# Class step between two passes: ScalarE zeroes the padded tiles, one group instead of two is loaded in it

### What does this kernel compute?

```python
# layer 0, cut to what matters
q, k, v = split(cond_out @ W_qkv)                  # 16 heads of 16
sim = (normalised(g) * normalised(q[:, REG:])).sum(-1).mean(-1)
sim = (sim - sim.min()) / (sim.max() - sim.min())  # min and max over all positions
pos = sim > 0.9                                    # the class of each position
logits = einsum(q * scale, k)
x_pos, x_neg = masked_attn(pos), masked_attn(~pos) # keys: 5 registers and one class
out = where(pos, x_pos, x_neg)                     # registers: mean of both
x = x + out @ W_proj + b_proj
# layer 1: a recurrence over the positions and a router with 8 experts
```

### Which lines change?

The class step keeps its arithmetic. The four padded tiles are zeroed by ScalarE copies of a zero column, in place of four GpSimd memsets, and the tiles of group 0 come first. SyncE loads values and inputs of group 0 without waiting for the zeroes, then `q_pad` and `k_pad` of group 0 alone, and no longer waits at its end for these loads. The loads of group 1, its mask rows and the two stores of mask rows to DRAM are issued by SyncE at the start of the masked pass. Several semaphores, here and in the first function, are merged into one with higher counts.

```diff
-        sp.wait_ge(pad_zero, 4)
         sp.wait_ge(qkv_kept, 80 * (PAIRS // 2))
-        for u in range(2):
-            cols = slice(u * GT, (u + 1) * GT)
-            for h in range(4):
-                r = slice(32 * h, 32 * h + HD1)
-                sp.dma_start(q[u][r], queries[h][0:HD1, :, cols]).then_inc(qk_loaded[u], 16)
-                sp.dma_start(k[u][r, :, h % 2], keys[h][0:HD1, :, cols]).then_inc(qk_loaded[u], 16)
-            values, inputs = group_rows(t, fv_d, u)
-            for a in range(2):
-                sp.dma_start(v[u][64 * a:64 * a + 64].rearrange("p j s w -> p (j s) w"), values).then_inc(room["v_loaded"][u], 16)
-            sp.dma_start(xrow[u][:], inputs).then_inc(room["x_loaded"][u], 16)
-        for u in range(2):
-            sp.wait_ge(rows_out, u + 1)
-            for r in range(2):
-                sp.dma_start(q[u][HD1 + r::32], first(r, u).unsqueeze(1).broadcast_to([1, 16, GT])).then_inc(qk_loaded[u], 16)
-        sp.wait_ge(rows_out, 3)
-        sp.dma_start(class_rows(fq_d), rowsT[0:64].unsqueeze(1).broadcast_to([64, H1, P])).then_inc(room["rows_stored"], 16)
-        for u in range(2):
-            sp.wait_ge(qk_loaded[u], 16 * 14)
+        values, inputs = group_rows(t, fv_d, 0)
+        for a in range(2):
+            sp.dma_start(v[0][64 * a:64 * a + 64].rearrange("p j s w -> p (j s) w"), values).then_inc(room["v_loaded"][0], 16)
+        sp.dma_start(xrow[0][:], inputs).then_inc(room["x_loaded"][0], 16)
+        sp.wait_ge(pad_zero, 2)
+        for h in range(4):
+            r = slice(32 * h, 32 * h + HD1)
+            sp.dma_start(q[0][r], queries[h][0:HD1, :, 0:GT]).then_inc(qk_loaded[0], 16)
+            sp.dma_start(k[0][r, :, h % 2], keys[h][0:HD1, :, 0:GT]).then_inc(qk_loaded[0], 16)
+        sp.wait_ge(rows_out, 1)
+        for r in range(2):
+            sp.dma_start(q[0][HD1 + r::32], class_first(rows4, r, 0).unsqueeze(1).broadcast_to([1, 16, GT])).then_inc(qk_loaded[0], 16)
...
     @block.scalar
     def _(act):
         act.activation(root[:], sims[:, PAIRS - 2:, H1:2 * H1], ACT.Sqrt).then_inc(rooted, 1)
-        act.wait_ge(pad_zero, 4)
+        act.wait_ge(nought_set, 1)
         for u in range(2):
-            act.wait_ge(rows_out, u + 1)
-            for r in range(2):
-                for a in range(2):
-                    act.dma_start(k[u][32 * a + HD1 + r::64, :, a],
-                                  first(2 + r, u).unsqueeze(1).broadcast_to([1, 8, GT])).then_inc(qk_loaded[u], 16)
-        act.wait_ge(rows_out, 3)
-        act.dma_start(class_rows(fk_d), rowsT[64:128].unsqueeze(1).broadcast_to([64, H1, P])).then_inc(room["rows_stored"], 16)
+            act.copy(q[u][:].rearrange("p t n -> p (t n)"), nought[:].broadcast_to([P, 4 * GT])).then_inc(pad_zero, 1)
+            act.copy(k[u][:].rearrange("p t a n -> p (t a n)"), nought[:].broadcast_to([P, 8 * GT])).then_inc(pad_zero, 1)
+        act.wait_ge(pad_zero, 2)
+        act.wait_ge(rows_out, 1)
+        for r in range(2):
+            for a in range(2):
+                act.dma_start(k[0][32 * a + HD1 + r::64, :, a],
+                              class_first(rows4, 2 + r, 0).unsqueeze(1).broadcast_to([1, 8, GT])).then_inc(qk_loaded[0], 16)

     @block.gpsimd
     def _(pool):
-        for tile in (*q, *k):
-            pool.memset(tile[:], 0.0).then_inc(pad_zero, 1)
...
# masked_pass, SyncE, ahead of its first wait
+        queries, keys = (x.rearrange("(t h) r n -> h r t n", h=4) for x in (fq_d, fk_d))
+        cols = slice(GT, 2 * GT)
+        for h in range(4):
+            r = slice(32 * h, 32 * h + HD1)
+            sp.dma_start(q[1][r], queries[h][0:HD1, :, cols]).then_inc(qk_loaded[1], 16)
+            sp.dma_start(k[1][r, :, h % 2], keys[h][0:HD1, :, cols]).then_inc(qk_loaded[1], 16)
+        for r in range(2):
+            sp.dma_start(q[1][HD1 + r::32], class_first(rows4, r, 1).unsqueeze(1).broadcast_to([1, 16, GT])).then_inc(qk_loaded[1], 16)
+            for a in range(2):
+                sp.dma_start(k[1][32 * a + HD1 + r::64, :, a],
+                             class_first(rows4, 2 + r, 1).unsqueeze(1).broadcast_to([1, 8, GT])).then_inc(qk_loaded[1], 16)
+        load_vx(1, 0, 1)
+        for n, table in enumerate((fq_d, fk_d)):
+            sp.dma_start(table[:, HD1:AUG].rearrange("h r (j n) -> (r j) h n", n=P),
+                         rowsT[64 * n:64 * n + 64].unsqueeze(1).broadcast_to([64, H1, P])).then_inc(S["rows_stored"], 16)
         sp.wait_ge(S["rows_stored"], 32)
```

More of the change, by code:

```diff
@@ L225, in star_pass @@
             "p_key_loaded", "p_wv_loaded", "p_wo_loaded", "p_rest_loaded"))
-        condT_ps, condT_done, ak_ps, av_ps, av_done, avw_ps, avw_done = (sem(s, n) for n in (
-            "p_condT_ps", "p_condT_done", "p_ak_ps", "p_av_ps", "p_av_done", "p_avw_ps", "p_avw_done"))
+        cond_ps, condT_done, av_done, avw_done = (sem(s, n) for n in ("p_cond_ps", "p_condT_done", "p_av_done", "p_avw_done"))
         hi_done, g_step, g_root = (sem(s, n) for n in ("p_hi_done", "p_g_step", "p_g_root"))
@@ L261, in _ @@
                 m = pe.transpose(pst[:, 0, k * B:(k + 1) * B], cond[:, k * P:(k + 1) * P], ident[0:B, 0:B])
-            m.then_inc(condT_ps, 1)
+            m.then_inc(cond_ps, 1)
             pe.wait_ge(condT_done, 1)
-            for w, out, ready in ((wk, psa[:, 0], ak_ps), (wv, psa[:, 1], av_ps)):
+            for w, out in ((wk, psa[:, 0]), (wv, psa[:, 1])):
                 if w is wv:
@@ L270, in _ @@
                                       start=(k == 0), stop=(k == KT - 1))
-                m.then_inc(ready, 1)
+                m.then_inc(cond_ps, 1)
             pe.wait_ge(av_done, 1)
@@ L280, in _ @@
                                   wo[64 * a:64 * a + 64, n], start=True, stop=True)
-                m.then_inc(avw_ps, 1)
+                m.then_inc(cond_ps, 1)
         @block.vector
@@ L289, in _ @@
             dve.wait_ge(key_loaded, 64)
-            dve.wait_ge(condT_ps, 1)
+            dve.wait_ge(cond_ps, 1)
             dve.tensor_copy(condT[:].rearrange("p k b -> p (k b)"), pst[:, 0, 0:KT * B]).then_inc(condT_done, 1)
-            dve.wait_ge(ak_ps, 1)
+            dve.wait_ge(cond_ps, 2)
             dve.tensor_tensor(akT[:], psa[:, 0].rearrange("p (m b) -> p m b", b=B), bc(bk[:], [P, HT, B]), ALU.add)
-            dve.wait_ge(av_ps, 1)
+            dve.wait_ge(cond_ps, 3)
             dve.tensor_tensor(avT[:], psa[:, 1].rearrange("p (m b) -> p m b", b=B), bc(bv[:], [P, HT, B]),
@@ L299, in _ @@
             for n in range(H0 // 2):
-                dve.wait_ge(avw_ps, n + 1)
+                dve.wait_ge(cond_ps, n + 4)
                 dve.tensor_copy(avw_rows[:, 2 * n:2 * n + 2], psv[:, 2 * (n % 2):2 * (n % 2) + 2, 0:D]).then_inc(avw_done, 1)
@@ L870, in masked_room @@
     room.update({n: sbuf(c, n, shape) for n, shape in (
-        ("rq", [P, 4, 2, 32]), ("rq_one", [P, 1]), ("wp", [P, KT, D]), ("bp", [P, D]), ("class_rowsT", [P, P]))})
+        ("rq", [P, 4, 2, 32]), ("rq_one", [P, 1]), ("wp", [P, KT, D]), ("bp", [P, D]), ("class_rowsT", [P, P]), ("class_first", [4, 4 * P]))})
     room.update({n: [sem(c, f"m_{n}{u}") for u in range(2)] for n in ("qk_loaded", "v_loaded", "x_loaded")})
@@ L893, in classes @@
     rows = sbuf(c, "class_rows", [P, 4, PAIRS])
-    rows4 = sbuf(c, "class_first", [4, 4 * P])
-    rowsT = room["class_rowsT"]
+    nought = sbuf(c, "nought", [P, 1])
+    rows4, rowsT = room["class_first"], room["class_rowsT"]
     q, k, v, xrow, rq, rq_one = (room[n] for n in ("q_pad", "k_pad", "v_half", "mxrow", "rq", "rq_one"))
@@ L900, in classes @@
     ps_f = c.enter_context(nc.psum_tensor("cls_f", [P, 512], F32))
-    rooted, ext_done, extT_ps, end_set, end_ps, rows_done, rows_ps, rows_out, pad_zero = (sem(c, "c_" + n) for n in (
-        "rooted", "ext_done", "extT_ps", "end_set", "end_ps", "rows_done", "rows_ps", "rows_out", "pad_zero"))
+    rooted, ends_done, turned, rows_out, pad_zero, nought_set = (sem(c, "c_" + n) for n in (
+        "rooted", "ends_done", "turned", "rows_out", "pad_zero", "nought_set"))
     step = sem(c, "c_step")
     block = c.enter_context(nc.Block())
[L906 to L910, removed]
     @block.sync
@@ L965, in _ @@
     def _(pe):
[L966 to L972, removed]
+        pe.wait_ge(ends_done, 1)
+        pe.transpose(ps_s[0:2, 0:P], ext[:], ident).then_inc(turned, 1)
+        pe.wait_ge(ends_done, 2)
+        pe.matmul(ps_s[:, P:P + 2], ones2[:], endrow[:], start=True, stop=True).then_inc(turned, 1)
+        pe.wait_ge(ends_done, 3)
         for u in range(2):
@@ L976, in _ @@
                 m = pe.transpose(bank[0:4, j * P:(j + 1) * P], rows[:, :, 2 * u + j], ident)
-            m.then_inc(rows_ps, 1)
-        pe.transpose(ps_t[:, 0:P], rows[:].rearrange("p r j -> p (r j)"), ident).then_inc(rows_ps, 1)
+            m.then_inc(turned, 1)
+        pe.transpose(ps_t[:, 0:P], rows[:].rearrange("p r j -> p (r j)"), ident).then_inc(turned, 1)
     @block.vector
@@ L989, in then @@
```

(17 more changed lines are left out.)

### Where does the old version spend its time?

The page is one execution under the profiler, slowest core; times in us unless marked ns, Lnnn a source line. Parts: engine busy times, 40 slices in busy tenths (PEclk is TensorE's granted clock), DMA queues, the critical chain, the costliest instruction groups (busy, mean ns, idle before and its releaser), DMA issues. The chain is left out here.

```text
span 1362.3 us, 42799 instructions
## 1 busy us (share of the span) xinstructions
PE 1240.4 (91%) x17154; PEld 1148.9 (84%) x17154; DVE 784.0 (58%) x1513; ACT 482.5 (35%) x1012; POOL 253.4 (19%) x513
## 2 busy tenths in 40 slices
PE   6599999999999999835899999869999999799997
PEld 4599999999999999734677777669999999798997
DVE  3666666666666666443466666454444443457775
ACT  2133333333333333412344444322222222254553
POOL 0021121221111111112122222160000000024442
PEclk9799999999999999877799999879999999898999
DMA  5201111111111110043555454191111111325550
GB/s 177 49 16 39 42 39 34 33 33 33 33 33 33 33 33 26 28 92 93 132 123 120 102 118 108 41 208 24 27 28 31 31 31 32 117 77 157 170 175 20
DMA packets 96081, 94.50 MB, mean 69 GB/s; under 512 B 21746, under 2 KB 90611, under 8 KB 95824
## 3 DMA queue, kind: packets, MB, share of 16 engines
q1 hardware_dynamic: 92208, 85.81, 24.6%
q0 software_dynamic: 2688, 7.17, 1.8%
q10 hardware_dynamic: 1120, 0.59, 0.2%
HBM read 63.96 MB, written 30.15 MB: 69 GB/s over the span
## 5 line engine op out<-in xcount | busy, mean ns | idle before, releaser
L840 POOL TENSOR_TENSOR pkey<-prob,sm 128x256 f32<-128x256 f32 x128 | 75.2, 614 | 424.0 <-DVE sm L658 424.0
L1592 ACT ACTIVATE fk<-ph,rb 128x64 f32<-128x64 f32 x128 | 34.5, 314 | 173.6 <-PE ph L1499 173.3
L1357 ACT COPY mprobT<-mps 128x512 f32<-128x512 f32 x64 | 37.4, 585 | 125.4 <-PE mps L1200 125.4
L1633 DVE TENSOR_SCALAR fk<-pm,ob 128x256 f32<-128x256 f32 x112 | 49.1, 479 | 47.4 <-PE pm L1516 47.4
L1514 PE MATMUL pm<-h_hi,ew_lo 128*128 128x256 f32 x224 | 66.1, 295 | 8.5 <-DVE h_lo L1638 8.5
L760 ACT ACTIVATE prob<-prob 128x528 f32<-128x528 f32 x64 | 42.6, 665 | 82.0 <-DVE prob L651 82.0
L1499 PEld LDWEIGHTS ph<-fk,wh 128*128 128x128 f32 x512 | 65.7, 197 | 6.0 <-ACT fk L1592 5.1
L1499 PE MATMUL ph<-fk,wh 128*128 128x64 f32 x512 | 66.7, 275 | 4.4 <-ACT fk L1592 4.4
L1142 POOL TENSOR_TENSOR rq<-q_pad,rq_one 16x40 f32<-16x40 f32 x128 | 32.1, 250 | 194.7 <-PE mps L1183 159.5
L1540 PE MATMUL py<-w_hi,hid_lo 128*128 128x256 f32 x224 | 66.6, 298 | 0.0
L1325 DVE TENSOR_TENSOR x<-mps,xb 128x256 f32<-128x256 f32 x32 | 13.6, 425 | 88.7 <-PE mps L1257 81.4
(11 more groups left out here) (340 smaller groups left out, 4306.8 us busy)
## 6 DMA issues: line engine op xcount, KB each, us to landing
fk<-in_L_ffn_w SPq DMA_DIRECT2D x16, 1024.0 KB, 7.6
v_half<-fv_d SPq DMA_DIRECT2D x32, 272.0 KB, 4.3
fv_d<-x1T SPq DMA_DIRECT2D x16, 272.0 KB
xrow<-in_x SPq DMA_DIRECT2D x16, 256.0 KB, 2.6
fq_d<-x1T SPq DMA_DIRECT2D x32, 128.0 KB
fk_d<-x1T SPq DMA_DIRECT2D x32, 128.0 KB
mxrow<-in_x SPq DMA_DIRECT2D x16, 256.0 KB, 4.6
hx_d<-x SPq DMA_DIRECT2D x32, 128.0 KB, 2.9
```

The costliest lines, as they stand in the source:

```text
L840: m = pool.tensor_tensor(pkey[:, SPB * half:SPB * half + SPB, q], prob[u][:, half, q, :, 1 - q:1 - q + L], bc(sm[u][:, half, q], [P, SPB, ...
L1633: dve.tensor_scalar(hid[:, f], pm[i % 2][:, m * 2 * P:(m + 1) * 2 * P], ob1[:, f:f + 1], 0.0, ALU.add, ALU.max).then_inc(mlp["hid_done"], 2)
```

### What were the times without the change?

| what | value |
|---|---|
| median of 3 runs | 1355.9 us (1355.58 to 1360.06) |
| the profiled execution's own time | 1364.28 us |
| span of its profile | 1362.3 us |
| mean granted TensorE clock | 0.949 |
| PE busy | 1240.4 us (91%) |
| DVE / ACT / POOL busy | 784.0 / 482.5 / 253.4 us |
| DMA packets, bytes | 96081, 94.50 MB |

### What was expected?

The prediction took transfers to bound the kernel between the passes, where the first score matmul waits for mask rows. Sum: 1355.9 - 12.0 (earlier first matmul) + 1.0 (stalls) = 1344.9 us; predicted 1345 us, range 1341 to 1351.

### What happened to the run time?

Change in run time: -1.3%.

| what | before | after |
|---|---|---|
| median | 1355.74 us (4 runs, 1354.21 to 1360.06) | 1340.71 us (4 runs, 1336.66 to 1342.45) |
| ratio, after to before | | 0.9873, 95% interval 0.9847 to 0.9900 |
| the profiled execution's own time | 1364.28 us | 1342.45 us |
| span of its profile | 1362.3 us | 1340.7 us |
| mean granted TensorE clock | 0.949 | 0.960 |

The medians differ by 15.0 us.

A forecast was written before the change was run, and what follows sets the result against it.

The forecast's parts named there:

- Transfers bound the kernel where the change acts: Between the passes: TensorE nearly idle, first score matmul waits for mask rows; it moves from 623.05 to 611.1 us, gaining 12.0.
- The last row transfer goes out at 607.1 and lands by 609.6: Class step: from 604.6 us ScalarE issues four row transfers, not eight, at 0.62 us each; landing estimated at 2.5 us.
- Little comes back; 1 us for stalls: Behind the first score matmul: second group's loads wanted at 621 us, third group's near 633; 1 us of loss allowed.

### Why the prediction missed its range while its mechanism held

**Main cause.** Before, SyncE issued the loads of two groups ahead of the first group's mask rows, and TensorE's first score matmul waited until these rows had landed. Issuing the second group's loads alone held SyncE from 605.24 to 611.29 us, and GpSimd, whose operation on the rows comes just before the first score matmul, could start only at 621.74:

```profile
605.24 0.48 SPq L924 DMA_DIRECT2D q_pad<-fq_d  x1
...
610.68 0.61 SPq L929 DMA_DIRECT2D mxrow<-in_x  x1
611.33 2.83 SPq L933 DMA_DIRECT2D q_pad<-class_first  x4
...
621.74 1.17 POOL L1142 TENSOR_TENSOR rq<-q_pad,rq_one 16x40 f32<-16x40 f32 x4 [21.45 <-POOLq L161]
```

In the changed kernel only one group is loaded ahead of the rows, and GpSimd starts at 610.53 us. The time from the start of the class step to the first score matmul fell from 28.9 us to 17.5 (17.9 in a second trace). With the second group's loads and the stores of mask rows deferred, and the GpSimd memsets kept, it was 16.4 us and the kernel took 1345.9 us against 1357.9; with the zeroing alone 26.0 us and 1354.9 against 1357.9; with the stores alone moved 28.7 us and 1358.0 against 1355.1. So the stores are worth 0.2 us there, and ScalarE's zeroing adds nothing at the first matmul once the loads are deferred. The loads were not moved by themselves; their share is taken by difference. Of the 12.5 us that the deferral saved, two more parts of the edit can have a share. The loads of values and inputs no longer wait for the zeroes; the loads began 3.5 us after the start of the class step instead of 5.4, so this is 1.9 us at most. And SyncE's closing wait, for the rows of both groups, is gone; before, the trace's last landing for the first group came at 620.65 us and for the second at 621.16, so this is 0.5 us. About 10 us are left for the second group's loads. The merged semaphores gained nothing ahead of the class step, which begins at 594.1 us before and 594.4 after.

**"Transfers bound the kernel where the change acts": right.** The rows landed earlier once the second group's loads no longer stood ahead of them, and the first matmul starts at 611.85 us where 611.1 was forecast. The gain at that point, forecast as 12.0 us, measured 11.2.

**"The last row transfer goes out at 607.1 and lands by 609.6": two errors that cancelled.** The forecast took the time at which the mask rows are ready from before, 604.55 us. But they were ready at 601.30, because VectorE's operations no longer met GpSimd's memsets. The kernel before, VectorE's operations and the memsets:

```profile
595.06 0.19 DVE L997 TENSOR_REDUCE alike<-root 128x2 f32<-128x32 f32 x1
...
595.87 3.62 POOL L955 MEMSET k_pad<- 128x2048 f32 x2
596.00 1.74 DVE L999 TENSOR_SCALAR high<-sim,far 128x32 f32<-128x32 f32 x1
597.78 1.74 DVE L1000 TENSOR_SCALAR low<-sim,far 128x32 f32<-128x32 f32 x1
```

The changed kernel, the same operations:

```profile
595.31 0.19 DVE L983 TENSOR_REDUCE alike<-root 128x2 f32<-128x32 f32 x1
...
595.75 0.24 DVE L985 TENSOR_SCALAR high<-sim,far 128x32 f32<-128x32 f32 x1
596.02 0.24 DVE L986 TENSOR_SCALAR low<-sim,far 128x32 f32<-128x32 f32 x1
```

Each of the last two had taken 1.74 us, close to the memset of a `k_pad` beside it (3.62 us for two), and takes 0.24 us without; the second ended at 599.52 us, the memsets at 599.49. A reduction took 0.19 us in both. The Trainium skill, in "SBUF — State Buffer", section "Who interferes with whom", has VectorE and GpSimd share a pair of SBUF ports as an exclusive lock, with `tensor_scalar` among the operations that can want it and `tensor_reduce` not. The traces agree with that rule, with 1.74 us against 0.24. The transfers of the rows then took longer than the 2.5 us allowed: the last was issued by 604.3 us, and GpSimd could start only at 610.53, 6.2 us later. The head start was lost again before the rows landed. That the forecast met the first matmul within 0.8 us is in part luck.

**"Little comes back; 1 us for stalls": this is the step that failed.** The forecast put all that lies behind the first score matmul at a loss of 1 us. The medians differ by 15.0 us and the first matmul came 11.2 us earlier, so 3.8 us were gained behind it instead. No loss is seen. The third group's loads were held up by the stores for 1.6 us and went out at 622.7 us, not at 628 as forecast. In the pair of traces the changed kernel gained another 6.5 us in the masked pass (254.4 against 247.9 us) and 3.8 us behind it (484.8 against 481.0). That is more than the medians have, since the trace of before is of a long execution, 1364.28 us. In place of 1344.9 us, the sum without that 1 us, and with the 11.2 us that the first matmul gained, would have been 1344.7, still above the 1340.7 us measured.

**In the traces the excess is time at half clock; how much of it belongs to the change stays open.** Behind the first score matmul TensorE was granted 1.2 GHz for 83.9 us in the trace of before and for 63.3 us in that of after. Work at half the clock takes at most twice as long, so the 20.6 us between can cost 10.3 us at most, and 10.3 us is what the pair of traces gained there. Over eight traces of the two kernels and their variants the masked pass took 247.6 to 257.6 us, but 238.0 to 240.0 with half of its time at 1.2 GHz taken off.

What decides how long the clock stays low is not shown. One suspect, a residual add that waits for a store behind 1.6 MB of weight loads, was taken away in both kernels; the wait of 7.3 us was gone and the time of the kernel before stayed, 1357.7 us against 1357.9. A short pause of TensorE inside one and the same group of score matmuls was followed by 17.1 us of half clock before (1.65 us of pause), by 3.4 us after (2.38 us), and by none with the zeroing alone moved to ScalarE (2.19 us). Nor is it shown that the change lowers this time. With two groups loaded in the class step the masked pass took 249.2 to 254.4 us, with one 247.6 to 257.6, so no gain there stands clear of the scatter. By the recorded clocks, 36 executions of the kernel before had a mean of 0.9534 and ten of the changed kernel 0.9595. As an estimate from these and the spans, that is 18 us less at half clock, 11 of them the shorter class step (granted clock 0.52 and 0.50 there); the other 7 would be worth 3.5 us at most. The deferral alone (four executions) had 0.9532 and the zeroing alone (ten) 0.9535, so neither part raised the mean clock by itself.

The changed kernel gained 17.2 us by the ratio of its first measurement (13.6 to 20.7) and 14.1 by that of the second (10.3 to 17.9); the 11.2 us of the class step lie inside the second interval and below the first.

**The range.** 1341 to 1351 us was laid around a sum of terms from one trace. Single executions of the changed kernel took 1336.7 to 1348.7 us, and of the kernel before 1345.0 to 1362.9 us; so the median of four may fall some us to either side. Their time goes with the clock: the two shortest of before, 1345.0 and 1346.6 us, had 0.958 and 0.960, the longest 0.949. The table of before hinted at the scatter: the profiled execution had taken 1364.28 us where the median was 1355.9.

### What carries over to other kernels?

Where a stage begins with small transfers that depend on late arithmetic, nothing that the stage does not need for its first step should be issued ahead of them: here one group's loads, 1.3 MB, cost about 10 us. Work that is moved off a resource is worth only what the last arrival gains; over 3 us off the arithmetic gained nothing once the loads were deferred, since the rows then took longer to land. And before a small forecast is given a narrow range, compare the profiled execution's own time with the median: a gap of 8 us says how far single executions lie apart. Then compare the time at half clock in two traces before an excess is put down to a mechanism.

### What did the runs show of the hardware?

- VectorE's `tensor_scalar` on 128x32 took 1.74 us beside GpSimd memsets of 128x2048 (1.81 us each) and 0.24 us without them, though the two work on different tiles. ScalarE zeroed the same tiles in 1.04 and 1.89 us (GpSimd: 0.92 and 1.81 us), and VectorE did not slow down beside it.
- The same kernel's masked pass took 247.9 and 251.3 us in two executions, with the TensorE clock at 1.2 GHz for 15.8 and 22.6 us of it. The same short pause of TensorE was followed by 17.1, 3.4 or 0 us at 1.2 GHz in three kernels. The first score matmuls ran at half clock after the idle class step in both kernels: granted clock 0.50 from 610 to 620 us in the changed one.
- Moving two 512 KB stores out of a stretch in which the transfer engines were fully busy did not shorten its last wait (7.2 us against 6.3). Taking one group's loads out as well let GpSimd start on the last rows at 610.53 us instead of 621.74.
